# A linear-attention output loop moved into the turns of a gather-driven edge stage

## What was changed

The second loop leaves `stage_project1`. Its work is done inside the first 50 turns of `stage_edges1`, one tile per two turns: in the odd turn TensorE forms numerators and denominators with the node rows on the partitions (132 columns per half), VectorE adds 1e-6 to 8 numbers a row, takes 8 reciprocals a row and multiplies, and TensorE transposes; in the even one TensorE projects (the bias comes in as a one-row matmul) and VectorE adds. ScalarE copies the queries and the transposed rows and sums the squares. Queries stay in SBUF over both stages, in a room that the own rows of the edge stage take over afterwards, so these are loaded late. The last 12 turns are no longer in the hardware loop but written out. The norm's scaling and the last addition come at the end of the edge stage. 40 more scatters are given to the expert stage. The accumulator's memset stands ahead of the wait for the records.

```diff
-SCATTERS_EARLY = 230
+SCATTERS_EARLY = 270
@@ stage_project1
-                        o.done(v.tensor_tensor(qT[:, bass.ds(u, 1), :].rearrange("p a n -> p (a n)"), lowq[:], highq[:], ALU.add))
+                        for c, t0, n, at in Q_PLACES:
+                            of = slice(at * NP, (at + n) * NP)
+                            o.done(v.tensor_tensor(qT[:, bass.ds(u * TB + t0, n), c, :], lowq[:, of].rearrange("p (t n) -> p t n", t=n),
+                                                   highq[:, of].rearrange("p (t n) -> p t n", t=n), ALU.add))
-            with dve.Fori(0, NB) as u:
-                wait_alone(dve, s_num, u + 1)
...
-                o.done(v.reciprocal(zT[:], zT[:]))
...
-                    wait_alone(dve, s_o, t + 1)
-                    v.tensor_tensor(row_of(k["normed"], t), row_of(k["normed"], t), ps_o[0:NP, j % 2, 0:D], ALU.add).then_inc(s_ok, 1)
...
-            over_tiles(o, lambda t: v.scalar_tensor_tensor(row_of(h, t), row_of(h, t), rs[:, bass.ds(t, 1)], n2[:], ALU.mult, ALU.mult))
-            o.done(v.tensor_tensor(k["x"][:], k["x"][:], h, ALU.add))
@@ stage_edges1, order of the turns
+        MIXED = (TN - 1) // 2
-            with eng.Fori(1, STEPS) as u:
+            with eng.Fori(1, MIXED) as u:
...
+            for u in range(MIXED, STEPS):
+                for j in range(RING):
+                    step(u * RING + 1 + j, j, u)
+        def mixing(i, j, u, odd, even):
+            if not known(i):
+                (odd if j % 2 == 0 else even)(u * 2 + j // 2)
+            elif i % 2:
+                odd((i - 1) // 2)
+            else:
+                even((i - 2) // 2)
@@ stage_edges1, SyncE
+            sp.wait_ge(s_num, TN)
             for h in range(H):
                 sp.dma_start(ownrow[h * B1:(h + 1) * B1], rows_of[:, :, h * W1:(h + 1) * W1]).then_inc(s_own, 16)
@@ stage_edges1, VectorE
+            o.done(v.memset(acc[:], 0.0))
             dve.wait_ge(s_rec, 16)
-            o.done(v.memset(acc[:], 0.0))
+            def divide(t):
+                wait_alone(dve, s_num, t + 1)
+                v.tensor_scalar(z8[:], ps_num[:, :, P:], 1e-6, None, ALU.add).then_inc(s_den, 1)
+                wait_alone(dve, s_den, t + 1)
+                v.reciprocal(z8[:], z8[:]).then_inc(s_rz, 1)
+                wait_alone(dve, s_rz, t + 1)
+                parts = [NP, DC, 4, P // 4]
+                v.tensor_tensor(att.rearrange("p (c h n) -> p c h n", c=DC, h=4), ps_num[:, :, 0:P].rearrange("p c (h n) -> p c h n", h=4),
+                                spread(z8[:].unsqueeze(3), *parts), ALU.mult).then_inc(s_att, 1)
+            def add_mix(t):
+                wait_alone(dve, s_mix, t + 1)
+                v.tensor_tensor(row_of(normed, t), row_of(normed, t), ps_out, ALU.add).then_inc(s_h, 1)
+                wait_alone(dve, s_h, t + 1)
+                v.tensor_tensor(row_of(k["x"], t), row_of(k["x"], t), row_of(normed, t), ALU.add).then_inc(s_x, 1)
...
                     raise_tops(i, add)
+                    mixing(i, j, u, odd, even)
...
+            rs = k["ms"]
+            dve.wait_ge(s_var, 1)
+            o.done(v.reciprocal(rs, rs))
+            o.settle()
+            dve.wait_ge(s_x, TN)
+            for t in range(TN):
+                o.done(v.scalar_tensor_tensor(normed[:, t, :], normed[:, t, :], rs[:, t:t + 1], n2, ALU.mult, ALU.mult))
+            o.settle()
+            o.done(v.tensor_tensor(k["x"][:], k["x"][:], normed, ALU.add))
@@ stage_edges1, ScalarE (stage_q and add_squares ahead of keep_hot, keep_attT at the turn's start)
+            def stage_q(t):
+                if not (known(t) and t == 0):
+                    wait_alone(act, s_num, t)
+                nc.scalar.activation(q, k["qT"][:, bass.ds(t, 1), :, :].rearrange("p a c n -> p (a c) n"), ACT.Copy).then_inc(s_q, 1)
+            def keep_attT(t):
+                if a_tile(t):
+                    wait_alone(act, s_attT, t + 1)
+                    nc.scalar.activation(attT, ps_attT, ACT.Copy).then_inc(s_attTk, 1)
+            def add_squares(t):
+                wait_alone(act, s_h, t + 1)
+                nc.scalar.activation(square, row_of(normed, t), ACT.Square, accum_out=k["ms"][:, bass.ds(t, 1)]).then_inc(s_sq, 1)
@@ stage_edges1, TensorE
                 if u is not None:
                     turn_marked(i)
+                    mixing(i, j, u, lambda t: None, room_for_hot)
                     turn_hot(i + 1, (j + 1) % RING)
                 if not (known(i) and i < 1):
                     add_up(i - 1, (j - 1) % RING)
                 if u is not None:
+                    mixing(i, j, u, lambda t: numerators(t, i), lambda t: outputs(t, i))
                     spread_to_edges(i, j)
+                    mixing(i, j, u, lambda t: turn_mix(t, i), lambda t: None)
+            def numerators(t, i):
+                if a_tile(t):
+                    wait_alone(pe, s_top, i + 1)
+                    wait_alone(pe, s_q, t + 1)
+                    for c in range(DC):
+                        last = mm(ps_num[:, c, :], q[:, c, :], kvz[:, c, :], start=True, stop=True)
+                    last.then_inc(s_num, 1)
+            def turn_mix(t, i):
+                if a_tile(t):
+                    wait_alone(pe, s_att, t + 1)
+                    wait_alone(pe, s_hTk, i + 2)
+                    for c in range(DC):
+                        last = nc.tensor.transpose(ps_attT[:, c, :], att[:, c * P:(c + 1) * P], k["ident"][0:NP, 0:NP])
+                    last.then_inc(s_attT, 1)
+            def outputs(t, i):
+                if a_tile(t):
+                    wait_alone(pe, s_top, i + 1)
+                    for c in range(DC):
+                        mm(ps_out, attT[:, c, :], wout[:, c, :], start=c == 0, stop=False)
+                    mm(ps_out, k["one"][0:1, 0:NP], bout[0:1, :], start=False, stop=True).then_inc(s_mix, 1)
```

More of the change, by code:

```diff
@@ L1664, in stage_project1 @@
         HC = P // MD
-        w, wa, wout = k["w_p1"], k["wa_p1"], k["wout_p1"]
-        n2, bout, gbias = k["n2"], k["bout_p1"], k["gbias"]
+        w, wa, gbias, qT, kvz = k["w_p1"], k["wa_p1"], k["gbias"], k["qT"], k["kvz"]
         same = m.sb("same", [P, P])
-        st = m.sb("st", [NP, TN, 6])
-        mean = m.sb("mean", [NP, TN])
         rs = m.sb("rs", [NP, TN])
-        tmp = m.sb("tmp", [NP, TN])
         eps6 = m.sb("eps6", [P, 1])
@@ L1684, in stage_project1 @@
         SPANS = ((0, 0, 3 * NP), (1, 3 * NP, 4 * NP), (2, 7 * NP, 3 * NP))
+        Q_PLACES = ((0, 0, TB, 0), (1, 3, 2, TB), (1, 0, 3, TB + 2))
         PIECES = ((0, 0, 3, 0, 0), (0, 3, 2, 1, 0), (1, 3, 2, 1, 2 * NP), (1, 0, 3, 2, 0))
-        qT = m.sb("qT", [P, NB, FLAT])
         lowq = m.sb("lowq", [P, FLAT])
         highq = m.sb("highq", [P, FLAT])
-        zT = m.sb("zT", [P, FLAT])
-        attT = m.sb("attT", [P, FLAT])
         rms = m.sb("rms", [NP, TN])
@@ L1696, in stage_project1 @@
         shift = m.sb("shift", [NP, H])
-        kv = m.sb("kv", [P, DC, P])
-        kz = m.sb("kz", [P, DC, P])
         ps_T = m.banks("ps_T", 3)
@@ L1716, in stage_project1 @@
         s_highq = m.sem("q_high_part")
-        s_ok = m.sem("outputs_added")
         s_qk = m.sem("kv_projected")
@@ L1731, in stage_project1 @@
         s_sc = m.sem("score_rows")
[L1732 to L1735, removed]
         s_v = m.sem("vector_steps")
@@ L1821, in _ @@
             v.memset(lin[:].rearrange("p t (h c) -> p t h c", h=H)[:, :, :, HD:], 1.0).then_inc(s_z, 1)
[L1823 to L1837, removed]
             dve.wait_ge(s_z, 2)
             o.done(v.tensor_copy(rs[:], k["ms"][:]))
-            root(1)
+            o.settle()
+            dve.sem_inc(s_ms, 1)
+            dve.wait_ge(s_rms, 1)
+            o.done(v.tensor_copy(rms[:], rs[:]))
+            o.settle()
+            o.done(v.reciprocal(rs[:], rs[:]))
+            o.settle()
             def step(u, first):
@@ L1876, in _ @@
             with dve.Fori(1, NB) as u:
-                o.enter(u - 1, 2)
+                o.enter(u - 1, 1 + len(Q_PLACES))
                 step(u, False)
@@ L1898, in _ @@
             dve.wait_ge(s_same, 3)
+            heads = same[:].rearrange("p (h d) -> p h d", h=HC)[:, :, 0]
             for c in range(DC):
-                v.tensor_tensor(kv[:, c, :], kv_of[c], same[:], ALU.mult).then_inc(s_kvk, 1)
-                v.tensor_scalar(kz[:, c, :], same[:], ks_of[c], None, ALU.mult).then_inc(s_kvk, 1)
-            o.settle()
-            with dve.Fori(0, NB) as u:
-                o.enter(u, 5 + 1 + TB)
-                wait_alone(dve, s_num, u + 1)
-                for bank, at, n in SPANS:
-                    o.done(v.tensor_scalar(zT[:, at:at + n], ps_p[:, bank, 0:n], 1e-6, None, ALU.add))
-                o.settle()
-                o.done(v.reciprocal(zT[:], zT[:]))
[L1911 to L1920, removed]
-                    wait_alone(dve, s_o, t + 1)
```

(107 more changed lines are left out.)

2 lines of the change are left out of this document (removed).

## What the kernel has to compute

```python
def _L1_mix_ref(x, w_norm1, w_qkv, w_out, b_out, w_norm2):
    # linear_attention, 8 heads of 32
    q, k = elu(q) + 1, elu(k) + 1
    kv = einsum('bnhd,bnhm->bhdm', k, v)
    z = 1.0 / (einsum('bnhd,bhd->bnh', q, k.sum(axis=1)) + 1e-6)
    out = einsum('bnhd,bhdm,bnh->bnhm', q, kv, z).reshape(B, N, D)
    h = x + (out @ w_out + b_out)
    return h + rmsnorm(h, w_norm2)

xn = _layernorm(x)
x = x + _L1_gnn_ref(xn, edge_index, ...) + _L1_mix_ref(xn[None], ...)[0]
x = x + _L1_ffn_ref(_layernorm(x)[None], ...)[0]
```

## Where the time went without the edit

| what | before |
|---|---|
| median of 3 runs | 3049.23 us |
| profiled execution, its own time | 3042.68 us |
| its span | 3041.0 us |
| VectorE busy / GpSimd busy / TensorE busy | 1888.3 / 1817.2 / 1658.6 us |
| gathers of the edge stage (L2179), 488 | 488.3 us busy, 1001 ns each |
| reciprocals of the second loop (L1910), 5 of 1250 columns | 39.8 us, 7966 ns each |
| scaling the 25 normed tiles (L1934) | 9.98 us |
| VectorE busy, 1905 to 2017 us | 87.55 us of 112 |
| DMA share, 1905 to 2017 us | 0.01 |
| GpSimd busy in the expert stage, 1550 to 1600 us | 0.00 us |

### One profiled run, no edit

How to read it: one execution, slowest core, us unless ns; L and a number is a source line. 1 busy time by engine, 2 the same in 40 slices (tenths; PEclk the granted TensorE clock), 3 DMA queues, 4 the chain that set the end, 5 groups by cost and what they waited for, 6 DMA issues and landing times. The chain is left out here.

```text
span 3041.0 us, 52864 instructions
## 1 busy us (share of the span) xinstructions
PE 1658.6 (55%) x12441; PEld 1219.2 (40%) x12442; DVE 1888.3 (62%) x5552; ACT 812.6 (27%) x2559; POOL 1817.2 (60%) x1828
## 2 busy tenths in 40 slices
PE   0587444066666664069992288424444454411797
PEld 0254333054445444046661166313443344411565
DVE  8775899387777775212224632777777777765322
ACT  0243111044444441023331332002333333321221
POOL 4777777677777777777705377317777777710000
PEclk9998666588887885589996688766666556655899
DMA  7000000433333330433333001025333333321100
GB/s 211 10 22 16 2 2 1 148 101 106 107 107 107 107 106 12 177 86 86 85 87 112 22 23 18 2 39 127 106 105 104 105 105 105 105 57 56 36 13 24
DMA packets 169704, 224.22 MB, mean 74 GB/s; under 512 B 77731, under 2 KB 129226, under 8 KB 169513
## 3 DMA queue, kind: packets, MB, share of 16 engines
q0 software_dynamic: 74368, 138.96, 16.7%
q1 hardware_dynamic: 95270, 84.55, 9.8%
HBM read 184.08 MB, written 39.29 MB: 73 GB/s over the span
## 5 line engine op out<-in xcount | busy, mean ns | idle before, releaser
L2179 POOL DMA_INDIRECT e_rows<-mid_table,e_rec x488 | 488.3, 1001 | 257.7 <-issue 135.2
L921 POOL DMA_INDIRECT e_rows<-mid_table,e_rec x440 | 421.5, 958 | 149.3 <-issue 89.2
L244 POOL DMA_INDIRECT mid_sorted<-p_record,p_row x391 | 411.8, 1053 | 160.1 <-issue 122.7
L244 POOL DMA_INDIRECT mid_sorted<-keep_record,keep_row x391 | 395.7, 1012 | 128.3 <-issue 119.5
L1083 PE MATMUL e_ps_A<-e_rows,e_hot 128*125 128x260 f32 x880 | 312.5, 489 | 0.0
L2435 PE MATMUL e_ps_mT<-keep_ident,e_marked 128*128 128x128 f32 x488 | 118.4, 424 | 176.0 <-DVE e_marked L2203 176.0
L1083 PEld LDWEIGHTS e_ps_A<-e_rows,e_hot 128*125 128x125 f32 x880 | 191.2, 241 | 25.9
L2397 ACT ACTIVATE e_acc<-e_state 128x66 f32 x488 | 126.1, 258 | 257.9 <-ACT e_acc L2397 209.5
L1068 PE MATMUL e_ps_T<-e_identb,e_hot 128*125 128x128 bf16 x446 | 85.4, 282 | 179.8 <-DVE e_hot L944 177.2
L1442 DVE COPY x_hidden<-x_ps_h 128x512 f32<-128x512 f32 x64 | 44.3, 691 | 220.8 <-PE x_ps_h L1471 220.8
L2435 PEld LDWEIGHTS e_ps_mT<-keep_ident,e_marked 128*128 128x128 f32 x488 | 95.7, 224 | 180.5 <-issue 180.5
(11 more groups left out here) (533 smaller groups left out, 4072.9 us busy)
## 6 DMA issues: line engine op xcount, KB each, us to landing
e_rows<-mid_table,e_rec POOLq DMA_INDIRECT x928
mid_expert_in<-p_zrow SPq DMA_DIRECT2D x1, 8192.0 KB
w<-in_L_ffn_w SPq DMA_DIRECT2D x16, 512.0 KB
x_w<-in_L_ffn_w SPq DMA_DIRECT2D x16, 512.0 KB
x_xs<-mid_expert_in SPq DMA_DIRECT2D x64, 128.0 KB
x_b<-in_L_ffn_b SPq DMA_DIRECT2D x64, 128.0 KB
mid_expert_out<-x_y SPq DMA_DIRECT2D x64, 128.0 KB
mid_sorted<-p_record,p_row POOLq DMA_INDIRECT x391
```

Of the source, the lines that this page charges most:

```text
L244: pool.indirect_dma_start(out=to, out_offset=bass.IndirectOffsetOnAxis(ap=row[:, t:t + 1].bitcast(U32), axis=0), in_=record[:, t, :], in_o ...
L921: pool.indirect_dma_start(out=rows[:, s % RING * 2 + j, :], out_offset=None, in_=k["table"], in_offset=bass.IndirectOffsetOnAxis(ap=rec[:, ...
L2179: pool.indirect_dma_start(out=rows[:, j, q, :], out_offset=None, in_=k["table1"], in_offset=bass.IndirectOffsetOnAxis(ap=rec[:, i * TG + q ...
```

## Measured

New time over old: 0.9573, so faster.

The changed kernel takes 2920.17 us (median of 4 runs, 2916.15 to 2920.86), the kernel before 3048.95 us (4 runs on that occasion). The ratio is 0.9573, with a 95% interval of 0.9556 to 0.959: 129 us less. The profiled execution of the changed kernel has a span of 2917.9 us, against 3041.0 us. TensorE is busy for 1684.7 us, VectorE for 1836.3 us and GpSimd for 1813.5 us: VectorE lost 52 us of work, less than half of what the kernel gained.

What follows compares the result with a forecast made beforehand. Bounds: VectorE working alone at the dense stage's end, GpSimd's gathers in the edge stage. Terms: -129 - 6 + 5 + 5 = -125 us, so 3049 becomes 2924 us, with 2906 to 2946 holding it 8 times in 10.

Steps and rivals of the forecast that it cites:

- The start of the edge stage: After the score table's write, end of dense stage: the edge stage begins near 1906 instead of 2035.3, 129 us less.
- The scatters: Expert stage: the 40 scatters moved ahead take 1.26 us each; the last comes near 1880 and does not hold the edge stage.
- The first gather: Start of the edge stage: it takes 7.7 us beside a long memset and own rows' load; moving both gives perhaps 6 us.
- The pace of the gathers: Edge stage turns: some VectorE operations between SBUF tensors stretch a gather by 0.3 us; 25 tiles cost about 5 us.
- The work in the turns: Edge stage: per two turns VectorE gets about 1.0 plus 1.0 us against 4.4 us idle; turns stay bound by gathers.
- The end of the stage: Behind the edge stage's last average: VectorE gets 17 us more, the output's writes hide 12.6 us; 5 us more.
- The strongest case against: Edge stage: engine hand-overs lock turns, each of 50 grows over 2.9 us beyond slack, adding 145 us; chance of slower 0.03.

## Review

### Why the prediction was right

**The main cause.** The kernel lost 129 us because the second attention loop left a stretch in which the next stage could not begin, and went into turns whose length the gathers set. From the score table's write to the load of the edge stage's records the profile had 139.8 us before and has 10.3 us after, 129.5 us less. In the turns the work costs nothing that the runs can tell: with all of it left out the changed kernel took 2918.9 us instead of 2920.2 us, and from the second to the last gather 627.8 instead of 627.5 us.

**The start of the edge stage** was forecast 129 us earlier and came 129.5 us earlier. The forecast was a subtraction of two positions in the timeline, less 10 us for the write to land. It said that VectorE works alone there, and that is not so. Of the middle of the stretch the trace of the kernel before has (length, then busy time of TensorE, its weight loads, VectorE, ScalarE and GpSimd, the granted share of TensorE's clock, and the transfers' share and rate):

```profile
1905.00:2017.00 112.00, 50.84 (x164) 37.46 (x164) 87.55 (x103) 0.32 (x1) 20.43 (x21) 0.72 0.01 0
```

TensorE was busy for 50.8 us of the 112, and VectorE waited 21 us for its projections. The sum came out all the same, since positions count such waits and the sum of VectorE's rows would not.

**The scatters.** The forecast said that 40 of them, given to the expert stage, would keep them off the path. They do: the last one is issued 30 us ahead of the load, and the expert stage is no longer for it (290.6 us from its first to its last store, 290.5 us before). With them given back the kernel took 2940.7 us, and the load came 2 us after the last scatter's end. The move of the loop and the move of the scatters are worth 129 us together; the scatters' part is 20 us, but only once the loop is gone.

**Cheaper reciprocals** are not the main cause, though 39.8 us of 1250-column reciprocals became 25 of 8 columns at 0.20 us. With the reciprocals left out of the kernel before, and nothing else changed, it took 3006.2 us instead of 3046.3 us. VectorE's whole work fell by 52 us, with the bias and the squares that other engines took over. If all of that had come off the old loop one for one, as the reciprocals did (39.8 us left out, 40.1 us gained), some 77 us of the 129 still need the move; this is an estimate, as the new form was not run in the old place. At full width in the new place reciprocals would matter again: an extra 256-column reciprocal per odd turn made the changed kernel 17 us slower.

**The first gather.** The forecast gave 6 us to "a long memset and the load of own rows" and did not say which. It is the memset's place alone: moved by itself in the kernel before, it brought the first gather from 7.70 to 1.02 us, while the load put off by itself left it at 7.70 us. The gain is 4.85 us, not 6, because the memset now stands in front: it starts 1.4 us after the records' load is issued and ends 6.9 us after it, and the records' conversion waits for it. Before, that conversion started 4.9 us after the load's issue.

**The pace of the gathers** was the term with a wrong reason. The forecast gave 5 us to additions between SBUF tensors that stretch a gather; the gathers' sum even fell, from 488.3 to 481.4 us, the 6.7 us of the first one, and the rest stayed. The stretching exists, but it depends on the moment and not on the count: the marking (VectorE's product of the gathered rows with the marks of their destinations, once a turn) lengthens a gather that is issued while it runs, from 0.95 us to 1.2 us at its usual place, and none of the 25 additions between SBUF tensors was running when a gather was issued. That is where they happened to fall, and nothing in the forecast's reasoning put them there. With this 0 for its 5 and 5 for its 6 the forecast's sum would have been -129 us, and 128.8 us were measured; the wrong term is nearly all of the 4 us that it was off.

**The work in the turns** was forecast at 2.0 us of VectorE's time per two turns against 4.4 us of idle time. It took 2.7 us of the idle time: VectorE's wait for rows fell from 2.2 to 0.8 us a turn. The operations are 1.6 us of that, and the waits between them are most of the rest, which the forecast had too small. The conclusion that a turn stays bound by the gathers held. The rule behind it, that work which fits into idle time is free, does not hold everywhere: with the moved work left out and a 0.55 us reciprocal ahead of the marking, in idle time of 2.2 us, the stage grew by 25 us.

**The end of the stage** was forecast 5 us longer and is 5.4 us longer: VectorE has 17.1 us of work behind the last average and the next load comes 1.0 us later, so 18.1 us behind the average's end; before, that load waited for the output's writes alone and came 12.7 us behind it.

**The strongest case against**, that the hand-overs between engines lock every turn and add 2.9 us beyond the slack, did not come near (its price of 145 us on top of 2924 us would also be 3069 us, not 3065 us): VectorE still waits 0.8 us for rows in every turn, and GpSimd waits 9.7 us in all for the ring, less than the 13.1 us before.

### What to carry to other kernels

Price a moved loop by positions in the timeline on the side it leaves, and by the wait of the engine that takes it on the side it enters; then ask which task (here the scatters) becomes last once the loop is gone, and move it in the same change. Work placed behind the last wait of a stage can often stand before that wait: here 10.3 us of scaling fitted into 10.9 us of idle time and gave back the 5.4 us that the move had cost. An engine's idle time is not free in every position when its instructions can hold those of the engine that sets the pace (here a gather of 0.95 us became up to 2.0 us long): check the duration of the pacing engine's instructions, not only its waits.

### What the runs showed of the hardware

A gather is held by a marking (VectorE's product of the gathered rows with the marks of their destinations) that runs while the gather is issued: issued 0.02 to 0.95 us into it, it ends 0.81 to 0.82 us after it, in all 735 cases of these profiles. In the changed kernel with a 256-column reciprocal in the odd turns, a gather issued 0.15 us into the 1.16 us marking (two SBUF inputs, 1024 columns) took 1.83 us and one issued 0.89 us into it 1.15 us; both ended 0.8 us after the marking. One issued during a 1.74 us reciprocal of one SBUF input took 0.95 us, and so did one issued 0.26 us ahead of the marking. The edge is not sharp: all 93 gathers issued 0.07 to 0.3 us ahead of a marking took 0.94 to 0.95 us, and of the 10 issued less than 0.07 us ahead 6 took 1.98 to 2.04 us. That made a 0.55 us reciprocal in VectorE's idle time lengthen the stage by 25 us over 61 turns (the kernel took 2945.6 against 2918.9 us), and a 1.09 us one in the same place shorten it by 10 us (2910.1 us). The Trainium skill's page "GPSIMD Engine Reference", Specifications, says that GpSimd's SBUF interfaces are shared with VectorE, with contention from instructions in a 2-port mode or with two SBUF inputs; the traces agree for the marking and the reciprocal.

A memset of 5.45 us, which has no input, goes with a first gather of 7.70 us, and the first gather takes 1.02 us once the memset is moved ahead of it. This is not the same pattern: the long gather is issued 1.15 us before the memset starts, and ends 1.10 us after it. Why is left open.

A reciprocal took VectorE 7966 ns for 1250 columns and 202 ns for 8 in the profiles before and after, and 1743 ns for 256: worked out from the first two, an estimate of 6.25 ns a column and 0.15 us for the instruction, which gives 1752 ns for 256. The marking's 1225 ns for 1024 columns is 1.2 ns a column; the Trainium skill's page "VectorE: DVE Perf Modes", in the section on the TRN2 errata, gives (N+151)/0.96 ns for an fp32 addition of two tensors, an estimate of 1224 ns for 1024 columns, and the trace agrees, though one of the marking's inputs is bf16.
